# The last layer's first half prepared inside the layer-6 steps, key rows cleared earlier, early rows in the second half's chain

### Which function is being tuned?

```python
x = x + ssm(layernorm(x))                     # layer 0
x = x + ffn(layernorm(x))                     # layer 1, Hadamard-folded weights
x = x + local_attention(layernorm(x))         # layer 2, with memory
x = x + ffn(layernorm(x))                     # layer 3
x = x + latent_attention(layernorm(x))        # layer 4, rotary latent
x = x + modulated_mlp(layernorm(x))           # layer 5, causal attention inside
x = x + shared_attention(layernorm(x))        # layer 6, one key head for 16 query heads
x = x + modulated_mlp(layernorm(x))           # layer 7, the last one

def modulated_mlp(hidden):                    # layers 5 and 7
    attn = causal_attention(rmsnorm(hidden, ln1_w), Wq, Wk, Wv, Wo)
    mod = 0.1 * tanh(attn @ A)
    h = rmsnorm(hidden, ln2_w)
    gate = silu(h @ W_in.T + mod * (h @ A) @ B)
    return hidden + (gate * (h @ W_up.T)) @ W_down.T
```

### What does the change do?

The stages after layer 6's attention for the first half (hT, out, stats, norm, nT), and the last layer's queries and keys of that half, are placed in gaps of layer 6's second-half steps; the values of that half follow in the list after the steps. That list is now `last_ahead`, in which the sixteen early rows of the last layer stand between the stages of the second half, two of them already after the last step. `key_ones` of layers 5 and 7 moves from step 27 to step 7 and 5 of the layer before, three steps apart instead of two. The stages of layer 4's first half are spread over half steps, the scaling of the modulated weights has another spacing, one stage of layer 6 moves ahead of its steps, and the number of warming products (`keep_warm`) changes.

```diff
@@ -286,6 +286,18 @@
             *ahead(6, 7), ("nT", 5, 1), *ahead(7, 16), ("rms", 5, 1)]
 
 
+def last_ahead():
+
+    def early(a, b):
+        return [("early", FIRST[LAST, 0, 0] + n) for n in range(a, b)]
+
+    k, q = (LAST, 1, "k"), (LAST, 1, "q")
+    return [*early(2, 4), ("hT", 6, 1), *early(4, 7), ("out", 6, 1), ("stats", LAST, 1), ("values", LAST, 0), *early(7, 10),
+            ("norm", LAST, 1), ("nT", LAST, 1), *early(10, 11), ("projection", *k), ("nT_own", 1), *early(11, 13), ("rest", *k),
+            ("projection", *q), ("second", *k), *early(13, 14), ("rest", *q), ("parted", *k), ("second", *q), *early(14, 15),
+            ("parted", *q), *early(15, 16), ("values", LAST, 1), ("rms", LAST, 1)]
+
+
 def make_plan():
     plan = [(name, 0, s) for s in range(HALVES) for name in ("stats", "norm")]
     plan += [("nT", 0, s) for s in range(HALVES)] + [("ssm", 0)]
@@ -312,39 +324,43 @@
         gaps.setdefault(2 * (FIRST[2, 0, 0] + 2 + i), []).append(("elu", 2, 1, i))
     gaps.setdefault(2 * (FIRST[2, 0, 0] + 3 + ELU_PARTS), []).extend([("memory", 2, 1), ("remembered", 2, 1), ("fetch_small",)])
     for n in range(3 * DK):
-        gaps.setdefault(2 * (FIRST[2, 0, 0] + 17 + 3 * n), []).append(("scale_mod", n))
+        gaps.setdefault(2 * (FIRST[2, 0, 0] + 16) + 5 * n, []).append(("scale_mod", n))
     for i in range(5):
         gaps.setdefault(2 * (FIRST[4, 0, 0] + 4 * i + 2) + 1, []).append(("fetch_shared", i))
-    for l, at in ((4, FIRST[2, 0, 0] + 60), (5, FIRST[4, 0, 0] + 27), (6, FIRST[5, 1, 0] + 3), (7, FIRST[6, 0, 0] + 27)):
+    for l, at in ((4, FIRST[2, 0, 0] + 60), (5, FIRST[4, 0, 0] + 7), (6, FIRST[5, 1, 0] + 3), (7, FIRST[6, 0, 0] + 5)):
         for s in range(HALVES):
-            gaps.setdefault(2 * (at + 2 * s), []).append(("key_ones", l, s))
+            gaps.setdefault(2 * (at + 3 * s), []).append(("key_ones", l, s))
     early, late2 = cut(2, 0, 3)
     spread_out(early, 2 * (FIRST[2, 1, 0] + 2), 2 * (FIRST[2, 1, 0] + 16))
     n = FIRST[4, 1, 0]
-    for at, what in ((2, ("hT", "out", "stats")), (4, ("norm", "rms")), (6, ("nT",))):
-        gaps.setdefault(2 * (n + at), []).extend(x for x in onward(4, 0) if x[0] in what)
+    for at, what in ((4, ("hT",)), (6, ("out",)), (7, ("stats",)), (9, ("norm", "rms")), (12, ("nT",))):
+        gaps.setdefault(2 * n + at, []).extend(x for x in onward(4, 0) if x[0] in what)
     spread_out(cut(4, 0, 6)[1], 2 * (n + 7), 2 * (n + 12))
     early4, late4 = cut(4, 1, 6)
     between, late5 = cut(5, 0, 8)
     early, late5 = late5[:3], late5[3:]
     spread_out(early, 2 * (FIRST[5, 1, 0] + 2), 2 * (FIRST[5, 1, 0] + 14))
-    for n, stage in ((65, ("parted", 4, 1, "q")), (128, ("rest", 6, 1, "q")), (129, ("second", 6, 1, "q")), (130, ("parted", 6, 1, "q"))):
-        gaps.setdefault(2 * n, []).insert(0, stage)
+    for at, stage in ((130, ("parted", 4, 1, "q")), (256, ("second", 6, 1, "q")), (257, ("parted", 6, 1, "q"))):
+        gaps.setdefault(at, []).insert(0, stage)
     front6 = onward(5, 1)
-    early6, late6 = cut(6, 0, 6)
-    spread_out(early6, 2 * (FIRST[6, 1, 0] + 2), 2 * (FIRST[6, 1, 0] + 14))
+    n = FIRST[6, 1, 0]
+    for at, what in ((4, ("hT",)), (6, ("out",)), (7, ("stats",)), (9, ("norm",)), (12, ("nT", "rms"))):
+        gaps.setdefault(2 * n + at, []).extend(x for x in onward(6, 0) if x[0] in what)
+    spread_out(cut(6, 0, 6)[1][:-1], 2 * (n + 7), 2 * (n + 12))
+    gaps[2 * n + 31] = [("early", FIRST[LAST, 0, 0]), ("early", FIRST[LAST, 0, 0] + 1)]
     after = {0: latent_ahead(), 1: rows_ahead_5(), 2: merged(late4, between, 0),
              3: merged(late5, front6[:front6.index(("stats", 6, 1))], 4) + shared_ahead(),
-             4: merged(late6, onward(6, 1), 4),
+             4: last_ahead(),
              5: [("hT", LAST, 0), ("rank", LAST, 0)] + hidden_stages(LAST, 0) + [("store",)]}
     for g, (a, b) in enumerate(SPANS):
         if g == 0:
             plan += [("remembered", 2, 0)]
         elif g == len(SPANS) - 1:
-            plan += [("early", n) for n in range(a, b) if split(n)]
             plan.append(("first_peaks",))
         for n in range(a, a + LEAD if g != 2 else a):
             plan.append(("ahead", n))
+            if g == 4 and n == a + LEAD - 1:
+                plan.append(("rest", 6, 1, "q"))
             if g == 1 and n - a in (2, 4, 8):
                 plan += {2: [("projection", 4, 1, "q")], 4: [("rest", 4, 1, "q")], 8: [("second", 4, 1, "q")]}[n - a]
         for n in range(a, b):
@@ -360,7 +376,7 @@
 
     warm = {("nT", 2, 1): 5, ("projection", 2, 1, "k"): 2, ("nT", 4, 1): 4, ("c", 4, 1): 1, ("projection", 4, 1, "k"): 1,
             ("hT", 4, 1): 1, ("out", 4, 1): 1, ("nT", 6, 1): 4, ("projection", 6, 1, "k"): 1,
-            ("nT", 7, 1): 5, ("nT_own", 1): 1, ("first_peaks",): 2}
+            ("hT", 6, 1): 1, ("out", 6, 1): 1, ("nT", 7, 1): 2, ("nT_own", 1): 1, ("first_peaks",): 1}
     for g, (a, b) in enumerate(SPANS):
         for n in range(a, a + lead(a)):
             warm["ahead", n] = (2, 1, (n - a) % 2, 1, 1, 0)[g]
@@ -368,7 +384,7 @@
         warm["early", SPANS[1][0] + n] = warm["early", SPANS[4][0] + n] = 1
     warm["ahead", SPANS[0][0]] = 4
     warm["ahead", SPANS[2][0]] = 0
-    warm["ahead", SPANS[5][0]] = 8
+    warm["ahead", SPANS[5][0]] = 2
     return warm
```

### What does the profiler show before the change?

How to read it: one execution, slowest core, us unless ns; L and a number is a source line. 1 busy time by engine, 2 the same in 40 slices (tenths; PEclk the granted TensorE clock), 3 DMA queues, 4 the chain that set the end, 5 groups by cost and what they waited for, 6 DMA issues and landing times.

```text
span 674.1 us, 11060 instructions; the slowest of 8 cores (665.5 to 674.1 us)
## 1 busy us (share of the span) xinstructions
PE 606.4 (90%) x4102; PEld 356.0 (53%) x4114; DVE 412.7 (61%) x883; ACT 280.3 (42%) x462; POOL 140.2 (21%) x232
## 2 busy tenths in 40 slices
PE   7889999888989989987999889989897889888988
PEld 5236887323332358853444447845685334463567
DVE  3866556799998624547985362483446967557222
ACT  2732212155776841301776433217210366740631
POOL 2902000313482300012213031012002111322100
PEclk9979999799997999977999989999999889998999
DMA  8760002010300000021302201100010100032000
GB/s 241 207 203 0 1 1 58 13 39 12 80 3 2 2 2 0 24 71 48 96 19 75 53 2 48 48 1 3 4 48 3 29 21 2 1 90 54 2 1 16
DMA packets 28308, 27.37 MB, mean 41 GB/s; under 512 B 8296, under 2 KB 24936, under 8 KB 27616
## 3 DMA queue, kind: packets, MB, share of 16 engines
q1 hardware_dynamic: 27056, 24.50, 13.1%
q0 software_dynamic: 1200, 2.17, 1.2%
HBM read 13.84 MB, written 0.26 MB: 21 GB/s over the span
## 4 chain that ended last, share of the span: by engine, by line
PE 65%; DVE 22%; ACT 5%; issue 4%; DMA 2%; POOL 1%; SPq 1%; DVEq 0%; ACTq 0%; POOLq 0%
DVE peaks L1495 12%; PE score L863 10%; PE pv L1099 9%; PE row L863 8%; PE score L1159 7%; PE score L1075 7%; PE row L1178 6%; PE row L1013 6%; PE pv L881 2%; PE row L1110 2%; ACT probs L1742 1%; PE row L872 1%; DVE exact L1615 1%; ACT oT L1764 1%; PE score L1270 1%
## 5 line engine op out<-in xcount | busy, mean ns | idle before, releaser
L1495 DVE TENSOR_REDUCE peaks<-row 128x1 f32<-128x512 f32 (+3 forms) x336 | 189.6, 620 | 34.9 <-PE row L1013 19.9
L1742 ACT ACTIVATE probs<-score 128x1024 f32<-128x1024 f32 (+1 forms) x168 | 164.5, 983 | 70.0 <-PE score L1075 48.0
L1013 PE MATMUL row<-stacks 48*128 48x512 bf16 (+4 forms) x336 | 101.3, 384 | 20.2 <-DVE peaks L1495 9.5
L1099 PE MATMUL pv<-probs,values 128*17 128x256 f32 (+1 forms) x1344 | 103.8, 381 | 8.9 <-ACT oT L1764 5.4
L1075 PE MATMUL score<-stacks 99*128 99x256 bf16 (+2 forms) x672 | 93.2, 274 | 1.2 <-DMA stacks<-peak_part 0.7
L1075 PEld LDWEIGHTS score<-stacks 99*128 99x128 bf16 (+1 forms) x672 | 44.3, 97 | 55.5 <-issue 48.4
L1013 PEld LDWEIGHTS row<-stacks 96*128 96x128 bf16 (+1 forms) x336 | 30.8, 99 | 60.7 <-DVE peaks L1495 36.6
L1907 POOL TENSOR_TENSOR peak_rest<-peak_rest,peak_part 8x128 f32<-8x128 f32 (+1 forms) x44 | 18.9, 430 | 204.6 <-ACT peak_rest L1756 204.2
L863 PE MATMUL score<-nT,wide 128*128 128x256 f32 x240 | 57.3, 381 | 2.9 <-DVE exact L1400 2.0
L1907 POOL TENSOR_TENSOR rstd<-veps,minus_half 128x1 f32<-128x1 f32 (+2 forms) x22 | 15.8, 718 | 203.0 <-DVE veps L1336 202.3
L1554 DVE SCALAR_TENSOR_TENSOR silu_g<-silu_g,score 128x512 f32<-128x512 f32 x28 | 19.3, 688 | 57.2 <-ACT silu_g L1776 30.6
(11 more groups left out here) (203 smaller groups left out, 807.2 us busy)
## 6 DMA issues: line engine op xcount, KB each, us to landing
stacks<-part SPq DMA_DIRECT2D x57, 128.0 KB
stacks<-part SPq DMA_DIRECT2D x36, 64.0 KB
stacks<-in_ff_ug SPq DMA_DIRECT2D x1, 2048.0 KB, 12.8
stacks<-peak_part SPq DMA_DIRECT2D x120, 2.0 KB
stacks<-part POOLq DMA_DIRECT2D x15, 128.0 KB, 2.7
stacks<-in_ff_down SPq DMA_DIRECT2D x1, 1024.0 KB, 11.8
wide<-in_mod_in SPq DMA_DIRECT2D x1, 1024.0 KB, 7.9
wide<-in_mod_up SPq DMA_DIRECT2D x1, 1024.0 KB, 11.1
```

Source lines behind the costliest of these rows:

```text
L1013: last = nc.tensor.matmul(b.t[:, 0:keys - k0], query(m, t), keys_of_head(l, h, slice(k0, keys)), start=True, stop=kind != "modulated")
L1099: last = nc.tensor.matmul(b.t[32 * c:32 * c + VW, q0:H], values_at(l)[:, kt, hk, :], probs[:, n % 2, slot(l, c), q0:], start=kt == 0, stop ...
L1495: ins = nc.vector.tensor_reduce(peak_of(m, t), b.t[:, 0:keys], AX.X, ALU.max, negate=True)
L1742: nc.scalar.activation(probs[:, n % 2, :, q0:], b.t[:, :, :].rearrange("p a (b t) -> p (a b) t", b=2)[:, :, q0:], ACT.Exp, scale=(8.0 if M ...
```

### How fast was the old version?

| what | value |
| --- | --- |
| time, median of 3 runs | 677.51 us (676.77 to 679.8) |
| profiled execution, its own time | 675.89 us |
| its span, slowest core (core 4) | 674.1 us |
| spans of the eight cores | 665.5 to 674.1 us |
| TensorE (PE) busy | 606.4 us, 90% |
| VectorE (DVE) busy | 412.7 us, 61% |
| ScalarE (ACT) busy | 280.3 us, 42% |
| GpSimd (POOL) busy | 140.2 us, 21% |
| mean granted TensorE clock, core 4 | 0.957 |
| chain that ended last | PE 65%, DVE 22%, ACT 5%, issue 4%, DMA 2% |

### Faster or slower?

The kernel needs nearly the same time, 0.47% less.

| what | before | after |
| --- | --- | --- |
| time, median of 17 runs each | 679.22 us | 675.52 us |
| ratio | | 0.9953, 95% interval 0.9935 to 0.9971 |
| profiled execution's span, slowest core | 674.1 us | 675.0 us |
| median span of the eight cores in it | 668.9 us | 667.6 us |
| TensorE busy, VectorE busy | 606.4, 412.7 us | 615.4, 407.9 us |

The changed kernel is 0.47% faster by the ratio, 3.2 us (interval 2.0 to 4.4 us). In some executions the cores of a die run at a lower clock, and on the chips of the experiments many did, so that beside the ratios the cores of undisturbed dies are compared. The slowest core of one profile is no measure for so small a difference, since it is chosen by where TensorE's clock fell. The higher TensorE busy time is no added work of that size either: core 5, the slowest after, had a mean granted clock of 0.938, core 4 before 0.957.

The account below looks back on a forecast made before the run. Bounds by turns: nearly full TensorE in layer 6's steps, then the second half's chain through all engines. Chain -6.1 us, projections +2.5, memsets +1, layer 4 -1: -3.6 us, giving 673.9 us, range 669.0 to 678.5.

Parts of the forecast that it names:

- The first half's projections cost about 2.5 us in the steps: Layer 6's second-half steps: the moved projections, TensorE work in nearly full steps, add about 2.5 us there.
- The chain ahead of the last layer shrinks by 6.1 us: Between layer 6's and the last layer's steps: 9.2 us leave the second half's chain, 1.5 and 1.6 us return.
- the moved projections: Chain ahead of the last layer: the first half's projections ahead of hT, 2.63 us, all leave it.
- the reductions between the stages: Same chain: early reductions now sit between the second half's own VectorE work, so 1.5 us of them is put back.
- 1.6 us for the wait on the last parts' transfer: End of that chain: a transfer wait the reductions covered before now shows and adds 1.6 us.
- 6.6 us of these: Out of that chain: sixteen early peaks, 5.31 us of VectorE, and six of eight warming products, about 1.3 us.
- Memsets stop VectorE and would hold the first half up: Layer 6: key-row memsets, 3.72 us together, stop VectorE and would delay a first half moved into the steps.
- The 1 us that was added for memsets among the peak reductions: Layers 5 and 7 together: their key-row memsets add 1 us, the rest absorbed by slack and rows computed ahead.
- 1 us back for layer 4's spread stages: Layer 4: spreading out its stages takes back about 1 us.

### Why the prediction came true in its number and not in its reasons

The forecast was 673.9 us from 677.5, 3.6 us less; measured were 3.2 us less (ratio 0.9953, 0.9935 to 0.9971). The range, the direction and the size hold; of the three outcomes it came to "within 0.5%", which had the chance 0.36, and not to "faster by over 0.5%" with 0.52. The place does not hold. The gain does not come from the preparation of the last layer but from the rest of the change. Its main shown causes are two waits of TensorE that went away, in layer 4's second-half steps (0.76 us) and in layer 6's first-half steps (0.9 us).

The change was run in its two parts. With only the part around layer 7 (the first half's stages in layer 6's gaps, the early rows in the second half's chain, the last key rows cleared early), the cores of undisturbed dies (all four cores at a granted clock above 0.945) took 0.65 us less than the kernel before (-2.3 to 1.6). Cut at the first and last score product of each layer, the spans show why: 3.08 us more in layer 6's steps, 3.0 us less behind them. With only the rest, they took 5.9 us less (2.2 to 7.0) on the same chip and 4.8 us less (3.9 to 5.9) on another, where the whole change took 4.0 us less (2.5 to 5.7).

Step by step:

- **The first half's projections cost about 2.5 us in the steps.** Right in kind and 0.6 us too small: 3.08 us measured (24.16 to 27.24 us). They are 2.93 us of TensorE work (23.52 us busy before, 26.45 after), and TensorE had 0.65 us free in these 24.17 us.
- **The chain ahead of the last layer shrinks by 6.1 us.** This step failed: it shrank by 3.0 us (35.06 to 32.05), 3.4 at full clock. Timelines of the kernel before (core 2) and of the changed one with 14 warming products (core 0), both at full clock there; layer 6's last score ends at 578.64 and at 583.22 us:

```profile
584.70 0.60 ACT L1678 ACTIVATE hT<-row 128x512 f32<-128x512 f32 x1
...
593.08 1.89 PE L863 MATMUL row<-nT,small 128*128 128x256 f32 x8
594.81 1.05 PE L863 MATMUL row<-wide,small 128*128 128x128 f32 x8
...
597.21 1.03 DVE L1435 TENSOR_TENSOR part<-rest,part 128x512 bf16<-128x512 f32 x2 [0.34 <-ACT part L1708]
...
605.54 0.38 PE L1013 MATMUL row<-stacks 96*128 96x512 bf16 x1
```

```profile
587.36 0.60 ACT L1694 ACTIVATE hT<-row 128x512 f32<-128x512 f32 x1 [1.94 <-PE row L888]
...
595.58 1.97 PE L879 MATMUL row<-nT,small 128*128 128x256 f32 x8 [0.51 <-issue]
598.82 1.12 PE L879 MATMUL row<-wide,small 128*128 128x128 f32 x8
...
600.45 4.44 SPq L860 DMA_DIRECT2D stacks<-part  x7
...
601.91 0.41 DVE L1451 TENSOR_TENSOR part<-rest,part 128x256 bf16<-128x256 f32 x1
...
606.62 0.38 PE L1029 MATMUL row<-stacks 96*128 96x512 bf16 x1 [0.27 <-DMA stacks<-part]
```

| from layer 6's last score, us | before | after |
| --- | --- | --- |
| hT copied | 6.66 | 4.74 |
| keys' projection starts | 14.44 | 12.36 |
| queries' projection starts | 16.17 | 15.60 |
| last part ends | 19.60 | 19.10 |
| first rows | 26.90 | 23.40 |

  With the first half's projections gone the chain runs 1.9 to 2.1 us ahead up to the keys' projection. Then the queries' projection, which came 1.73 us behind the keys', comes 3.24 us behind: the transpose of its input now stands behind the keys' projection, and an early row and a copy lie between. So the last part is only 0.5 us earlier. That the order of these stages is the cause is read from the timeline and was not tried by itself. With the early rows in one block at the end instead, the last part ended 18.44 us after the last score: so the moved projections gave 1.2 us and not 2.6, and the reductions between the stages took back 0.7 us and not 1.5.
- **1.6 us for the wait on the last parts' transfer.** This term was mis-sized, and it is the larger part of the miss. From VectorE's last part to the first rows there are 4.3 us: three issues of 0.6 us each and 2.05 us to the landing. Before, the same way took 7.3 us (19.60 to 26.90 in the table), filled by the early reductions and the warming products. The forecast took 6.6 us of these out and put 1.6 back, 5.0 us less; measured were 3.0 us less, so the term should have been 3.6. With the early rows in one block again, behind the second half's other VectorE work, the stretch was 34.95 us, against 31.6.
- **Memsets stop VectorE and would hold the first half up.** The first half of the sentence is right, the second fell: with the last key rows cleared late again layer 6's second half and the stretch behind it stayed the same to 0.02 us. The 1 us that was added for memsets among the peak reductions was nothing either: layer 4's first-half steps took 25.75 us before and 25.74 after, layer 6's 27.41 with the memsets and with them moved out. The peak reductions of 1.29 us a pair were not lengthened by a memset over them.
- **1 us back for layer 4's spread stages.** Right: 0.76 us. The 0.9 us in layer 6 from the stage moved ahead of its steps was not in the sum.

So the sum was right by luck. It was too hopeful by 3.1 us for the chain, 0.6 us for the projections and 0.2 us for layer 4, and too cautious by 1 us for the memsets and 0.9 us for layer 6. The measured stretches alone give 1.6 us less than before, half of what was measured in all, and the forecast had no term for the rest.

What stays open is that rest. The two waits make 1.7 us, and the cores of undisturbed dies show 4.0 to 4.8. In the profiles of the kernel without the part around layer 7, it lies in stretches that contain half clock (TensorE granted 1.2 GHz, not 2.4): layer 7's steps took 20.5 us on 11 of 16 cores, where the kernel before took 22.1 to 23.3 on all eight, and 0.6 to 0.7 us each went, on average, from layer 2's second-half steps and the stretch behind them. Why fewer of the half-clock stretches meet work that TensorE bounds was not tried. For layer 2 the profiles narrow it down: its second-half steps took 48.0 to 48.3 us on all 16 cores profiled with the old spacing of the weight scaling and of the key rows of layers 4 to 6, and 47.3 to 47.5 us on 38 of the 64 cores with the new one. The whole change has no higher mean clock (0.962 on the cores of undisturbed dies, 0.965 before; 0.968 without the part around layer 7); some of its half clock falls into the chain, where it costs little.

### What carries over to other kernels?

When work is taken out of a chain that ends in a transfer, ask what the work was covering: here 5.3 us of reductions hid 4.3 us of issues and landing. Moving TensorE work from a latency-bound chain into steps in which TensorE is full costs all of it, and pays only where the chain really waited for it. A one-step shift that puts other products between a transpose and the product that needs its copy, or that starts a transfer earlier, was worth 0.8 to 0.9 us, and the large move nothing. A forecast whose sum comes out can still be wrong in its place: only running the parts of a change by themselves tells.

### What did the runs show of the hardware?

- GpSimd's memset (1.8 us) stops some VectorE instructions and not others. Tensor-scalar operations in SBUF took 3.88 us for a pair of 0.74 us (two memsets over it), and 1.89 us for one of 0.17; a pair of peak reductions from PSUM kept 1.29 us with a memset over it. The Trainium skill says so ("SBUF — State Buffer", section "Who interferes with whom"): a tensor_scalar can take the port pair that VectorE shares with GpSimd, and the one that comes second blocks for the whole instruction, while tensor_reduce on trn2 never contends. The traces agree.
- The last transfer of the parts took 2.05 us from its issue to its landing, issued from the sync engine's queue. The Trainium skill ("DMA: Bandwidth & Descriptors", section "Anatomy of one DMA — SWDGE (gpsimd) path") gives a fixed cost of about 2.0 us a DMA for the GpSimd path, and the bytes on top. This transfer went by another path and came near that figure. Transfers that were issued from GpSimd's queue took 1.6 us for 8 KB and 2.7 us for 128 KB here (medians of the profile after), so for the small ones the measured time is below the page's fixed cost, and the measurement decides.
- A lower clock costs little where TensorE isn't the limit: the stretch of 31.66 us at 2.4 GHz throughout took 31.68 us on another core at a mean granted clock of 0.89, and 32.1 us at most. Where it is the limit, layer 7's 16 steps went from 20.5 to 22.5 us.
